# Router logits as four more columns of two projections, with memory scores and three maxima one step earlier and a new order of the pieces

### What is the reference?

```python
# attention: q, k, v from x; mem_score from decayed outer products of line coordinates
gate = sigmoid(x @ memg_w.T + memg_b)
gated = mean(sigmoid(mem_score_t * mem_scale) * gate, axis=-1, keepdims=True)
attn = (seq_out + gated * (x @ memv_w.T + memv_b)) @ out_w.T + out_b
x = layernorm(x + attn)
# experts
logits = x @ wr + br
topk_vals, topk_idx = top_k(logits, 2)
gates = softmax(topk_vals, axis=-1)
h = gelu(einsum('nd,edh->enh', x, w1) + b1); y = einsum('enh,ehd->end', h, w2) + b2
c = gelu(b1) @ w2 + b2                       # per expert
out = sum over the two of gates * (y_selected - c_selected + c.sum(axis=0))
x = layernorm(x + out)
```

### What was edited?

The router's logits no longer come from the normalised rows. Since x1 = (y - mean) / deviation with y = x + attn, the logits are (y @ (wr minus its column means)) / deviation + br. The centred router weights are appended as four columns to the input projection of the lines (for the part from x) and, multiplied by the output weights, as four columns to the output projection (for the part from attn). VectorE's residual addition then covers 260 columns, and one multiplication by the inverse deviation gives the logits. The piece `x1_rows` and TensorE's `logits` disappear. A one-time piece `router` in step 0 prepares the columns. The gate's bias and the logits' bias are added on TensorE by a small matmul of three rows (the bias as three bf16 parts), in place of an addition on VectorE, and ScalarE writes the gate inputs directly where they are used. `memory_scores` runs one step earlier (for sequence i-1 instead of i-2), and pieces 0, 1 and 2 of the second half of the maxima run at the end of the preceding step as `ahead_maxima`. The order of all pieces of a step is rewritten, and the tail list is shorter by the four `x1_rows`.

```diff
-        ("late_maxima", 0), ("scores", 0), ("late_maxima", 1), ("o_tokens", 0), ("scores", 1), ("scores", 2), ("o_tokens", 1),
...
-        ("first_rows", 0), ("scores", 38), ("values", 9), ("scores", 39), ("values", 10), ("values", 11),
+        ("nothing", 0), ("scores", 0), ("values_in", 0), ("scores", 1), ("scores", 2), ("o_tokens", 0), ("o_tokens", 1), ("scores", 3),
+        ("scores", 4), ("o_tokens", 2), ("late_maxima", 3), ("o_tokens", 3), ("late_maxima", 4), ("late_maxima", 5), ("load_w2", 0),
...
+        ("scores", 36), ("first_weights", 0), ("maxima_rows", 0), ("scores", 37), ("ahead_maxima", 0), ("memory", 4), ("scores", 38),
+        ("ahead_maxima", 1), ("first_weights", 1), ("memory", 5), ("scores", 39), ("ahead_maxima", 2), ("memory_scores", 0),
+        ("values", 9), ("values", 10), ("values", 11), ("first_weights", 2), ("first_weights", 3), ("first_rows", 0),
...
-        (15, 0): [("x1_rows", 0), ("store", 0)], (15, 1): [("x1_rows", 1)],
-        (16, 0): [("x1_rows", 2)], (16, 1): [("x1_rows", 3)],
-        (17, 0): [("logits", 0)], (17, 1): [("gates", 0)],
+        (15, 0): [("logits", 0), ("store", 0)], (15, 1): [("gates", 0)],
...
-            parts["memory_scores"] = t
+            parts["memory_scores"] = c
...
-                def x1_rows(n):
-                    b = i - 2
-                    act.wait_ge(x1t_ready, n_of(4 * b + n + 1))
-                    act.activation(x1_t[:, n, :, :], ms_bank(i, n)[:, 0:D].rearrange("p (k t) -> p k t", k=KC), ACT.Copy).then_inc(x1t_done, 1)
...
-                    act.activation(gate_raw[:, place_of(n), :], bank[:, 256:256 + H], ACT.Copy, scale=1.0 / W_SCALE)
+                    if n == 0:
+                        act.wait_ge(res_in[1 - par], n_of(16 * half(b) + 16))
+                    act.activation(sg[:, 1, :].rearrange("p (h c) -> p h c", c=C)[:, :, place_of(n)], bank[:, ROUTE_AT:ROUTE_AT + H], ACT.Copy,
+                                   scale=1.0 / W_SCALE)
+                    act.activation(res_of[1 - par][:, n, D:DE], bank[:, ROUTE_AT + H:ROUTE_AT + ROUTE_COLS], ACT.Copy, scale=1.0 / W_SCALE)
...
-                    last = project(out[:, 64:272], 1 - par, COL_LN, 208, 2 + n * P, False)
-                    last.then_inc(ln_ready, 1)
+                    project(out[:, 64:276], 1 - par, COL_LN, 212, 2 + n * P, False, False)
+                    pe.matmul(out[:, ROUTE_AT:ROUTE_AT + ROUTE_COLS], three_rows[:, :], route_parts[:, :], start=False, stop=True,
+                              skip_group_check=True).then_inc(ln_ready, 1)
...
-                        last = pe.matmul(out[:, 0:D], z_t[:, n, kc, :], w_o[:, kc, :], start=kc == 0, stop=kc == KC - 1)
+                        last = pe.matmul(out[:, 0:DE], z_t[:, n, kc, :], w_o[:, kc, :], start=kc == 0, stop=kc == KC - 1)
...
-                        last = pe.transpose(out[:, kc * P:(kc + 1) * P], res[:, n, kc * P:(kc + 1) * P], ident[:, :])
...
-                            last = pe.matmul(out[:, E * n:E * n + E], x1_t[:, n, kc, :], w_r[:, kc, :],
-                                             start=n == 0 and kc == 0, stop=kc == KC - 1, skip_group_check=True)
...
-                    dve.tensor_tensor(res[:, n, 0:D], ms_bank(i, n)[:, 0:D], res[:, n, 0:D], ALU.add).then_inc(y_done, 1)
+                    dve.tensor_tensor(res[:, n, :], ms_bank(i, n)[:, 0:DE], res[:, n, :], ALU.add).then_inc(y_done, 1)
...
-                    dve.tensor_tensor(lg[:, :, :], ms_bank(i, 0)[:, 0:C * E].rearrange("p (n e) -> p n e", e=E),
-                                      b_r[:, :].unsqueeze(1).broadcast_to([P, C, E]), ALU.add).then_inc(lg_done, 1)
+                    r_chain(dve.tensor_tensor(lg[:, :, :], res[:, :, D:DE], rs[:, 1, :].unsqueeze(2).broadcast_to([P, C, E]), ALU.mult))
+                    r_wait()
+                    dve.tensor_tensor(lg[:, :, :], lg[:, :, :], b_r[:, :].unsqueeze(1).broadcast_to([P, C, E]), ALU.add).then_inc(lg_done, 1)
...
-                    s_chain(dve.tensor_tensor(sg[:, 1, :].rearrange("p (h c) -> p c h", c=C), gate_raw[:, :, :],
-                                              gate_b[:, :].unsqueeze(1).broadcast_to([P, C, H]), ALU.add))
...
-                     "memory_scores": lambda _: memory_scores(i - 2), "memory_gates": lambda _: gates(i - 2),
+                     "maxima": lambda n: maxima(i, 0, n), "late_maxima": lambda n: maxima(i - 1, 1, n), "ahead_maxima": lambda n: maxima(i, 1, n),
+                     "memory_scores": lambda _: memory_scores(i - 1), "memory_gates": lambda _: gates(i - 2),
```

The one-time preparation on TensorE, with its small results read back by VectorE:

```diff
+                def router(part):
+
+                    out = st_ps[1]
+                    if part == 0:
...
+                        for kc in range(KC):
+                            last = pe.matmul(out[:, 0:E], one_of_d[:, 0:1].broadcast_to([P, P]), w_r[:, kc, :], start=kc == 0, stop=kc == KC - 1,
+                                             skip_group_check=True)
+                    elif part == 1:
+                        pe.wait_ge(router_done, 1)
+                        for k in range(KC):
+                            for kc in range(KC):
+                                last = pe.matmul(out[:, 8 + E * k:8 + E * k + E], w_o_by_out[:, kc, k * P:(k + 1) * P], w_r[:, kc, :],
+                                                 start=kc == 0, stop=kc == KC - 1, skip_group_check=True)
+                    else:
+                        pe.wait_ge(router_done, 4)
+                        for kc in range(KC):
+                            pe.matmul(out[:, 16:16 + E], out_b_cols[:, kc:kc + 1].broadcast_to([P, P]), w_r[:, kc, :], start=kc == 0, stop=False,
+                                      skip_group_check=True)
+                            last = pe.matmul(out[:, 16:16 + E], v_b[:, kc:kc + 1].broadcast_to([P, P]), w_o[:, kc, D:DE], start=False,
+                                             stop=kc == KC - 1, skip_group_check=True)
+                    last.then_inc(router_ready, 1)
```

More of the change, by code:

```diff
@@ L26 @@
 COL_QK, COL_VM, COL_W1, COL_LN = 0, 512, 1024, 1088
-COL_END = 1296
+COL_ROUTE = 1296
+COL_END = 1300
+DE = D + 4
 LN_EPS = 1e-5
@@ L43 @@
 REGION = ROWS + N
-ROW = D + 4
+ROW = DE
+ROUTE_AT, ROUTE_COLS = 256, H + E
 BLOCKS = N // P
@@ L66, in stages_of_a_step @@
[L66 to L81, removed]
@@ new lines, in stages_of_a_step @@
+        ("values_in", 1), ("late_maxima", 6), ("memory_gates", 0), ("lines_in", 0), ("z", 0), ("values_in", 2), ("lines_in", 1),
+        ("late_maxima", 7), ("scores", 5), ("z", 1), ("late_maxima", 8), ("z", 2), ("lines_in", 2), ("turn", 0), ("values_in", 3),
+        ("split", 0), ("late_maxima", 9), ("lines_in", 3), ("late_maxima", 10), ("z", 3), ("scores", 6), ("z_rows", 0),
+        ("late_maxima", 11), ("scores", 7), ("late_maxima", 12), ("late_maxima", 13), ("z_rows", 1), ("values", 0),
@@ new lines, in stages_of_a_step @@
+        ("late_maxima", 14), ("z_rows", 2), ("scores", 8), ("late_maxima", 15), ("turn", 1), ("z_rows", 3), ("late_maxima", 16),
+        ("projection", 0), ("turn", 2), ("scores", 9), ("late_maxima", 17), ("late_maxima", 18), ("projection", 1),
+        ("late_maxima", 19), ("projection", 2), ("projection", 3), ("layernorm", 0), ("queries", 0), ("scores", 10), ("scores", 11),
+        ("layernorm", 1), ("late_maxima_rows", 0), ("maxima", 0), ("queries", 1), ("scores", 12), ("seed", 0), ("maxima", 1),
@@ new lines, in stages_of_a_step @@
+        ("layernorm", 2), ("router", 0), ("scores", 13), ("norms", 0), ("layernorm", 3), ("maxima", 2), ("maxima", 3), ("values", 1),
+        ("values", 2), ("scores", 14), ("scores", 15), ("turn", 3), ("tables", 0), ("queries", 2), ("scores", 16), ("scores", 17),
+        ("queries", 3), ("router", 1), ("scores", 18), ("maxima", 4), ("scores", 19), ("maxima", 5), ("normalise", 0), ("values", 3),
+        ("scores", 20), ("maxima", 6), ("scores", 21), ("maxima", 7), ("normalise", 1), ("maxima", 8), ("scores", 22), ("maxima", 9),
@@ new lines, in stages_of_a_step @@
+        ("scores", 23), ("values", 4), ("normalise", 2), ("maxima", 10), ("scores", 24), ("maxima", 11), ("scores", 25),
+        ("maxima", 12), ("maxima", 13), ("scores", 26), ("maxima", 14), ("scores", 27), ("values", 5), ("maxima", 15), ("maxima", 16),
+        ("normalise", 3), ("scores", 28), ("logits", 0), ("scores", 29), ("values", 6), ("values", 7), ("values", 8), ("scores", 30),
+        ("gates", 0), ("scores", 31), ("rank", 0), ("memory", 0), ("first_expert", 0), ("maxima", 17), ("maxima", 18), ("scores", 32),
@@ new lines, in stages_of_a_step @@
+        ("memory", 1), ("scores", 33), ("scores", 34), ("maxima", 19), ("memory", 2), ("scores", 35), ("memory", 3), ("router", 2),
+        ("scores", 36), ("first_weights", 0), ("maxima_rows", 0), ("scores", 37), ("ahead_maxima", 0), ("memory", 4), ("scores", 38),
+        ("ahead_maxima", 1), ("first_weights", 1), ("memory", 5), ("scores", 39), ("ahead_maxima", 2), ("memory_scores", 0),
```

(47 more changed lines are left out.)

102 lines of the change are left out of this document (43 added, 59 removed).

### Where does the old version spend its time?

How to read it: one execution, slowest core, us unless ns; L and a number is a source line. 1 busy time by engine, 2 the same in 40 slices (tenths; PEclk the granted TensorE clock), 3 DMA queues, 4 the chain that set the end, 5 groups by cost and what they waited for, 6 DMA issues and landing times. The chain is left out here.

```text
span 1008.2 us, 26642 instructions
## 1 busy us (share of the span) xinstructions
PE 919.4 (91%) x7976; PEld 672.1 (67%) x7977; DVE 730.4 (72%) x2690; ACT 595.5 (59%) x1357; POOL 429.7 (43%) x412
## 2 busy tenths in 40 slices
PE   5699999998999999999998988999999989999960
PEld 2255657656656576565664777888888978899850
DVE  5648788896897888988986687765654775555564
ACT  4166555563565555645556567676686756666663
POOL 8237054373454543734547524322223253232333
PEclk8799999999999999999999999999999999999985
DMA  6774103224023032140131632332223233233265
GB/s 188 238 229 138 34 22 118 75 74 136 30 76 117 22 117 76 48 131 14 38 133 57 223 127 38 49 49 44 44 52 72 39 86 54 46 51 50 40 193 182
DMA packets 60086, 89.48 MB, mean 89 GB/s; under 512 B 8636, under 2 KB 49488, under 8 KB 58928
## 3 DMA queue, kind: packets, MB, share of 16 engines
q1 hardware_dynamic: 44356, 60.48, 19.8%
q0 software_dynamic: 13728, 21.90, 11.3%
q10 hardware_dynamic: 1876, 5.51, 1.6%
HBM read 52.26 MB, written 35.47 MB: 87 GB/s over the span
## 5 line engine op out<-in xcount | busy, mean ns | idle before, releaser
L2038 DVE CUSTOM_DVE_ANT_0 junk<-sm,mask_ts 128x512 bf16<-128x512 f32 (+3 forms) x512 | 220.0, 486 | 57.7 <-PE sm L1433 55.8
L1158 ACT ACTIVATE arena_b<-st 128x512 f32<-128x512 f32 x320 | 180.3, 598 | 108.8 <-PE st L1395 107.7
L999 POOL DMA_INDIRECT sums<-arena_b x64 | 113.1, 1767 | 252.8 <-DVE arena_b L2277 242.8
L2239 DVE TENSOR_TENSOR arena_b<-arena_b 128x256 f16<-128x256 f32 (+1 forms) x280 | 115.7, 427 | 96.4 <-ACT arena_b L1240 93.1
L1393 PE MATMUL st<-arena_a 128*128 128x384 f16 (+3 forms) x512 | 127.4, 306 | 9.3 <-DMA arena_a<-max_row 7.9
L1433 PE MATMUL sm<-arena_a 128*128 128x512 f16 (+3 forms) x512 | 111.7, 307 | 9.9 <-DVE maxes L2038 5.9
L1590 PE MATMUL st<-arena_b,arena_a 128*128 128x256 f16 (+1 forms) x840 | 112.3, 271 | 6.5 <-DVE arena_b L1918 4.9
L1603 PE MATMUL pv<-arena_a,arena_b 128*128 x816 | 112.2, 274 | 0.0
L1590 PE MATMUL sm<-arena_b,arena_a 128*128 128x256 f16 (+1 forms) x840 | 110.7, 268 | 0.0
L1603 PE MATMUL sm<-arena_a,arena_b 128*128 x792 | 109.5, 274 | 0.0
L1236 ACT ACTIVATE arena_b<-sm,arena_b 128x256 f32<-128x256 f32 (+1 forms) x140 | 65.6, 469 | 65.8 <-PE sm L1590 50.7
(11 more groups left out here) (371 smaller groups left out, 1729.4 us busy)
## 6 DMA issues: line engine op xcount, KB each, us to landing
arena_b<-slots SPq DMA_DIRECT2D x32, 260.0 KB, 2.8
arena_a<-w SPq DMA_DIRECT2D x8, 1024.0 KB, 5.6
arena_b<-x_tr SPq DMA_DIRECT2D x8, 512.0 KB, 3.8
q_rows<-arena_b SPq DMA_DIRECT2D x32, 128.0 KB
k_rows<-arena_b SPq DMA_DIRECT2D x32, 128.0 KB
res<-x_tok POOLq DMA_DIRECT2D x8, 512.0 KB, 4.3
sums<-res SPq DMA_DIRECT2D x8, 512.0 KB, 3.4
arena_a<-q_rows SPq DMA_DIRECT2D x30, 128.0 KB
```

Source lines behind the costliest of these rows:

```text
L999: pool.indirect_dma_start(sums, bass.IndirectOffsetOnAxis(ap=token_now[:, 1 - par, m:m + 1], axis=0), y_out[1 - par][:, m, :], None, compu ...
L1158: act.activation(probs[:, q, :], st_ps[piece % 2][:, :], ACT.Exp, scale=SCORE_SCALE).then_inc(exp_done, 1)
L2038: last = dve.tensor_tensor_reduce(junk[:, n % 3, at:at + width], sm_ps[n % 3][:, at:at + width], mask_ts[:, T - width:T], 1.0, NEG, ALU.ad ...
L2239: dve.tensor_tensor(g_lo[par][:, hc, 0:rows], g_32[:, hc % 4, 0:rows], g_hi[par][:, hc, 0:rows], ALU.subtract).then_inc(hid_done, 1)
```

### How fast was the old version?

| what | before |
|---|---|
| time, median of 3 runs (lowest to highest) | 1012.58 us (1009.34 to 1014.34) |
| time of the profiled execution; its span | 1010.09 us; 1008.2 us |
| TensorE matmuls busy | 919.4 us (91%) |
| TensorE weight loads busy | 672.1 us (67%) |
| VectorE busy | 730.4 us (72%) |
| ScalarE busy | 595.5 us (59%) |
| GpSimd busy | 429.7 us (43%) |
| mean granted clock of TensorE, share of full speed | 0.963 |

### Faster or slower?

Change in run time: -2.6%.

| what | before | after |
|---|---|---|
| time, median (lowest to highest) | 1013.46 us (1009.34 to 1016.89) | 987.12 us (986.46 to 987.62) |
| ratio, 95% interval | | 0.9741 (0.9703 to 0.9779) |
| span of the profiled execution | 1008.2 us | 984.6 us |
| TensorE matmuls busy | 919.4 us | 892.8 us |
| TensorE weight loads busy | 672.1 us | 662.7 us |

The kernel became 26.3 us faster.

The account below looks back on a forecast made before the run. TensorE was taken to bound the attention steps: 26.9 us removed less 4.8 added leaves 22, some 6 given back, so 1012.6 - 16 = 996.6, about 997 us, 8 times in 10 between 985 and 1008.

Parts of the forecast that it names:

- TensorE is the bound, so work that leaves it comes off.: Attention steps: TensorE, busy 69.01 of 70 us, sets the time; removing 26.9 us of its work shortens it if VectorE keeps pace.
- Moving the memory scores and three maxima alters when VectorE works, hardly how much.: VectorE in the steps: the moved pieces leave its amount of work about the same; no gain was set down.
- The waits of TensorE for the maxima should rise, and 6 us are given back.: Shorter steps: VectorE's share grows, TensorE's waits of 6.1 and 5.9 us rise, returning some 6 of 22 us.
- The sum of 22 us of work: TensorE over eight elements: 26.9 us of logits matmuls and row transposes removed, 4.8 us of new work added, 22 us left.
- the 32 bias matmuls: New small 20-column matmuls on TensorE, put at 0.06 us each, 1.9 us in all.
- the one-time preparation: Ten fp32 matmuls on TensorE, two instructions each, put at 2.4 us, partly inside the idle start.
- the rewritten order breaks the pace: Seven 70 us stages each lose 5.5 us of idle TensorE, 38.5 against 22 won: about 1029 us; slower had chance 0.09.

### Why the time fell into the range and the reasons for it did not hold

The main cause of the 26.3 us is the rewritten order together with the memory scores that run one step earlier: these alone, with the three early maxima, the old router and all of its matmuls, took 995.67 us against 1014.08, 18.4 us less (997.99 us without the early maxima). The columns on top of that order are worth another 8.5 us (995.67 to 987.12). The prediction had 22 us from the columns, 6 of them given back to longer waits, and nothing from the order.

- **"TensorE is the bound, so work that leaves it comes off."** This is the step that failed, in the order of pieces from which it was read. It was read from TensorE being busy 69.01 of 70 us in a stretch of the steps. With the columns alone, in the old order, 26.9 us of matmuls were gone, about 10 us of small ones had come, and the kernel took 1010.66 us, 3.4 us less. With 27.9 us of idle matmuls put into the kernel after it took 993.32 us, only 6.2 us more, but there some of them filled a wait for a transfer. The busy share of TensorE overstated the work. The same matmuls of a step were recorded as 64.4 to 64.8 us in the old order and as 62.8 us in the new one, at full granted clock: ends are modelled, and short waits between matmuls hide in them. On the matmul busy share the Trainium skill says in "Perfetto Trace Analysis", section "Identifying the Most-Contended Engine", that it is no good measure of how near TensorE is to its roofline, and that the share of the weight loads is one of two to use instead. The trace agrees on the first: matmuls filled 98% of the step from 280.4 to 346.3 us (64.44 of 65.90 us) where the new order needs less for the same ones. Weight loads filled 62% of it (41.08 us); whether that is the better measure no run here shows.

- **What the new order took away is waiting, and only part of it is assigned.** VectorE must read a bank of maxima before TensorE can fill it again, and each takes its pieces strictly in the order of the kernel's list. In the four loop steps, 268.6 us before and 259.5 us in the new order with both pieces moved and the old router, VectorE's waits for the maxima matmuls fell from 23.6 to 1.3 us, but 12.1 us of waits for the logits (1.9 before) came in their place, and its idle time fell only from 41 to 36 us. TensorE's recorded waits for VectorE fell from 3.2 to 1.3 us. Late starts of maxima matmuls within 60 ns of the end of VectorE's read, which the rows do not show as waits, add up to about 4 us before and 2 us in the new order, by an estimate from the start times in the two traces. That is some 4 of the 9 us; which waits make up the rest stays open.

- **"Moving the memory scores and three maxima alters when VectorE works, hardly how much."** How much held (VectorE 730.4 us busy before, 731.3 after), but the moves were set down as worth nothing, which was wrong: the when was the gain. In the new order with only the maxima moved the kernel took 1028.32 us, with only the memory scores moved 997.99, with both 995.67, with neither 1031.63. Left at the start of a step in the new order, the memory scores hold VectorE for 4.3 us, and TensorE stands for 3.3 to 4.0 us, waiting for a bank of maxima, in each of the four loop steps. In the old order the same two moves cost 6.7 us (1020.76). So it is the fit of the places that gains, not a place by itself. Which of the other places in the rewritten list matter was not tried.

- **"The waits of TensorE for the maxima should rise, and 6 us are given back."** They fell from 12.0 to 1.0 us. Something else was given back, to the transfer of a row of maxima that the next step needs. In the kernel after TensorE reaches the next step about 3 us earlier than the ten transfers of query and key rows ahead of that row in the DMA queue allow, and waits 3.1 to 3.5 us in each of the four loop steps; at three of these waits the granted clock falls for some microseconds. Therefore the four loop steps take 259.9 us after, against 259.5 us with the same order and the old router: the columns gave nothing there. With that row first in the queue the four steps take 248.7 us and the kernel 976.85 us.

- **The sum of 22 us of work came near what the columns can give, but not in the old order.** From the new order with the old router to the new order with the columns and the row of maxima first in the queue the time falls from 995.67 to 976.85 us, 18.8 us. Part of that may be the queue's own, since it was not tried with the old router, where TensorE waits 1.6 us in all for the row. Two terms were undersized: the 32 bias matmuls have 5.5 us of recorded time and not 1.9, the one-time preparation 5.0 us and not 2.4, each as a group by itself, overlaps with other groups not taken off.

- **The way to a slower kernel, "the rewritten order breaks the pace", 1029 us, was a real one.** The rewritten order with the three maxima moved, the memory scores left in place and the old router takes 1028.32 us. TensorE is idle for 21 us in its four loop steps, 9 us in the kernel before. That the two times agree is chance: the prediction set 38.5 us of lost time against 22 us won by the columns, and this run lost 14 us and had no columns. What spares the kernel is the move of the memory scores, which the prediction had not connected with the order.

- **At the seam to the expert tiles** the early memory scores stand ahead of the rows of the first tile, which waits 11.65 us for them. With the memory scores behind those rows the wait is 6.1 us, new waits of 5.2 us appear in the tiles, and the time (985.66 us, runs from 979.78 to 987.66) does not tell whether anything is gained. The expert tiles themselves became 7.8 us shorter; no run isolates why. TensorE's recorded waits in them fall from 13.7 to 8.8 us, chiefly because a wait of 4.2 us for the rows of a tile is gone, while the long wait of 11.65 us lies ahead of them. In the profiled executions the tiles take 395 to 396 us in the three kernels with the old order, the one with the columns among them, and 388 to 394 us in the eight with the new one.

So the time fell into the range by luck: a gain that was not foreseen, from the order with the early memory scores, was larger than the shortfall of the one that was, from the columns.

### What carries over to other kernels?

A matmul busy share of 98% does not show that TensorE bounds a stage: ask what the same matmuls take in another order, or put idle ones in and see whether the time rises, and look which waits they fill. Where two engines hand banks back and forth in fixed orders, find the longest block of one of them and put it where the other needs nothing from it; try it together with the order, since here each alone cost time (17.6 and 6.7 us) and both together gained 18.4. And when a stage becomes shorter, look at what its first instruction needs next: a small transfer behind ten others in one queue took the whole gain of the columns back in the four loop steps.

### What did the runs show of the hardware?

A wait of 3.1 us cost TensorE more than itself. In the kernel after, around one wait for the row of maxima (busy times by stretch, granted clock as the third number from the end):

```profile
299.00:302.30 3.30, 3.30 (x43) 1.66 (x41) 3.20 (x12) 1.17 (x2) 1.81 (x2) 1.00 0.81 240
302.30:305.40 3.10, 0.06 (x4) 0.00 (x0) 2.88 (x8) 0.60 (x1) 0.80 (x1) 1.00 0.59 143
305.40:309.00 3.60, 3.54 (x15) 1.73 (x16) 0.00 (x0) 1.69 (x5) 0.00 (x0) 0.68 0.86 221
309.00:314.00 5.00, 5.00 (x35) 3.74 (x34) 3.76 (x15) 1.65 (x5) 2.65 (x4) 0.89 0.57 88
```

The granted clock is 1.00 up to the wait, 0.68 on average in the 3.6 us behind it and 0.89 in the 5 us after that, so part of each stretch ran at the lower of the two levels, 1.2 and not 2.4 GHz. By an estimate from these figures (0.32 of 3.6 us and 0.11 of 5.0 us) that is another 1.7 us of full-speed time.

In the last step of the kernel after, VectorE's first operation of the memory scores took 3.06 us, where its median is 0.55 us, and a later one 2.38 us, median 0.23 us:

```profile
545.40 3.06 DVE L2143 TENSOR_TENSOR mr<-rdm,lines 128x384 f32<-128x384 f32 x1
...
551.14 2.38 DVE L2154 TENSOR_TENSOR s<-s,ninv 128x64 f32<-128x64 f32 x1
```

GpSimd's additions in the same stretch:

```profile
545.68 2.35 POOL L913 TENSOR_TENSOR arena_b<-arena_b 128x1024 f32<-128x1024 f32 x1
548.12 2.90 POOL L916 TENSOR_TENSOR arena_b<-arena_b 128x256 f32<-128x256 f32 x3
551.10 2.34 POOL L918 TENSOR_TENSOR arena_b<-arena_b 128x1024 f32<-128x1024 f32 x1
```

Each of the two long ones lies over an addition of GpSimd and ends just behind it (548.46 and 553.52 us against 548.03 and 553.44). The Trainium skill, "SBUF — State Buffer", section "SBUF: two separate sides", says that a VectorE operation with two SBUF inputs and a GpSimd operation that reads SBUF share a pair of ports, which one of them holds for the whole of its instruction; the trace agrees in that VectorE's two operations, each with two SBUF inputs, took 3.06 and 2.38 us and ended 0.43 and 0.08 us behind the additions. By the records the first of them began 0.28 us ahead of its addition, but records of GpSimd are rough.
